# Adjacency chunks of three item tiles, and the last 16 items in one stacked matmul

### What does this kernel compute?

```python
h = item_feat @ W_item.T + b_item                       # 10000 x 128
b = layernorm(x) @ W_user.T + b_user
x = x + relu(adj @ h + b)                               # adj is 10000 x 10000, 400 MB
x = x + ffn(layernorm(x))                               # softmax gate, best of 8 experts, capacity 1563
```

### What was edited?

A chunk is now three tiles, 26 chunks a block, each one transfer of 750 KB from memory laid out chunk by chunk (6,000 bytes a partition in place of 4,000). The rings are 6 `raw`, 4 `a_hi` and 3 `a_lo`; the function `freed` says which earlier chunk held a buffer. The 16 last items are loaded three times, to partitions 0, 32 and 64 of one tile; ScalarE rounds all, VectorE replaces the second group by its low part, and `h_hi` has the high part of `h` in the first two groups and the low part in the third. One matmul over 96 partitions then does what three did. The side work between the chunks is moved to corresponding chunk numbers, and `h` of three tiles is made at a time.

```diff
-CT = 2
+CT = 3
 FULL = KT // CT
 CHUNKS = FULL + 1
-PER_ROW = 26
-RAW = 10
-SPLIT = 5
+RAW = 6
+HI = 4
+LO = 3
+STACK = 32
+RS = 3 * STACK
+ITM = 3
...
-        h_lo = sb("h_lo", [P, (KT + 1) * D], f32r)
+        h_lo = sb("h_lo", [P, KT * D], f32r)
...
-        raw_rest = sb("raw_rest", [P, U])
-        a_hi = [sb(f"a_hi{i}", [P, CT * U], f32r) for i in range(SPLIT)]
-        a_lo = [sb(f"a_lo{i}", [P, CT * U], f32r) for i in range(SPLIT)]
+        raw_rest = sb("raw_rest", [RS, U])
+        a_hi = [sb(f"a_hi{i}", [P, CT * U], f32r) for i in range(HI)]
+        a_lo = [sb(f"a_lo{i}", [P, CT * U], f32r) for i in range(LO)]
+        a_rest = sb("a_rest", [RS, U], f32r)
...
+        def freed(u, c, ring):
+
+            if c >= ring:
+                return u * CHUNKS + (c - ring + 1)
+            return u * CHUNKS + ((FULL - 1 - c) // ring * ring + c + 1 - CHUNKS)
...
                     if not (first and c < RAW):
-                        sp.wait_ge(lo_ready, u * CHUNKS + (c - RAW + 1))
-                    row, at = c * CT // PER_ROW, c * CT % PER_ROW
-                    sp.dma_start(raw[c % RAW][:], adj_main[u, row, :, at * U:(at + CT) * U]).then_inc(raw_full[c % RAW], 16)
-                    if c == 10:
+                        sp.wait_ge(lo_ready, freed(u, c, RAW))
+                    sp.dma_start(raw[c % RAW][:], adj_main[u, c]).then_inc(raw_full[c % RAW], 16)
+                    if c == 7:
...
-                        sp.dma_start(raw_rest[0:REST, :], adj_rest[u, :, :]).then_inc(rest_full, 16)
+                        for i in range(3):
+                            sp.dma_start(raw_rest[i * STACK:i * STACK + REST, :], adj_rest[u, :, :]).then_inc(rest_full, 16)
...
             def split_high(u, c):
...
-                if not (type(u) is int and u == 0 and c < SPLIT):
-                    act.wait_ge(chunk_done, u * CHUNKS + (c - SPLIT + 1))
-                nc.scalar.activation(a_hi[c % SPLIT][:, 0:tiles(c) * U], source(c), ACT.Copy).then_inc(hi_ready, 1)
+                loads = (FULL - c % RAW - 1) // RAW + 1
+                act.wait_ge(raw_full[c % RAW], (u * loads + (c // RAW + 1)) * 16)
+                if not (type(u) is int and u == 0 and c < HI):
+                    act.wait_ge(chunk_done, freed(u, c, HI))
+                nc.scalar.activation(a_hi[c % HI][:], raw[c % RAW][:], ACT.Copy).then_inc(hi_ready, 1)
+
+            def round_rest(u):
+                act.wait_ge(rest_full, (u + 1) * 48)
+                if not (type(u) is int and u == 0):
+                    act.wait_ge(chunk_done, u * CHUNKS)
+                nc.scalar.activation(a_rest[:], raw_rest[:], ACT.Copy).then_inc(hi_ready, 1)
...
             def split_low(u, c):
                 dve.wait_ge(hi_ready, u * CHUNKS + (c + 1))
-                n = tiles(c) * U
-                nc.vector.tensor_tensor(a_lo[c % SPLIT][:, 0:n], source(c), a_hi[c % SPLIT][:, 0:n].bitcast(f32),
+                if not (type(u) is int and u == 0 and c < LO):
+                    dve.wait_ge(chunk_done, freed(u, c, LO))
+                nc.vector.tensor_tensor(a_lo[c % LO][:], raw[c % RAW][:], a_hi[c % HI][:].bitcast(f32),
                                         ALU.subtract).then_inc(lo_ready, 1)
+
+            def lower_rest(u):
+
+                dve.wait_ge(hi_ready, (u + 1) * CHUNKS)
+                low = a_rest[STACK:2 * STACK, :]
+                nc.vector.tensor_tensor(low, raw_rest[STACK:2 * STACK, :], low.bitcast(f32), ALU.subtract).then_inc(lo_ready, 1)
...
-                    if c == 2:
+                    if c == 1:
                         stats_1(u, par)
...
-                        if c == 32:
+                        if c == 23:
                             place(u - 1)
...
+            def rest_product(u, par):
+
+                if type(u) is int and u == 0:
+                    pe.wait_ge(hlo_ready, CHUNKS)
+                pe.wait_ge(lo_ready, (u + 1) * CHUNKS)
+                nc.tensor.matmul(acc[par][:], h_hi[0:RS, KT * D:], a_rest[:], start=False, stop=True).then_inc(chunk_done, 1)
...
-                        if c == 30:
+                        if c == 22:
                             count(u - 1)
```

More of the change, by code:

```diff
@@ L46 @@
 IDENT, TRI, ONES, REV, EOFF, TOK0, CONST_W = 0, 128, 256, 384, 416, 448, 452
-WIT, WUT, BITEM, ITREST, GATEW, GATEB, BUSER, B1, B2, WEIGHT_W = 0, 128, 256, 384, 400, 408, 440, 441, 473, 481
+WIT, WUT, BITEM, ITREST, GATEW, GATEB, BUSER, B1, B2, WEIGHT_W = 0, 128, 256, 384, 480, 488, 520, 521, 553, 561
 def build(nc, adj_main, adj_rest, x, item_t, const, weights, w1, w2, out):
@@ L80, in stream @@
         h_hi = sb("h_hi", [P, (KT + 1) * D], f32r)
-        h_lo = sb("h_lo", [P, (KT + 1) * D], f32r)
+        h_lo = sb("h_lo", [P, KT * D], f32r)
         raw = [sb(f"raw{i}", [P, CT * U]) for i in range(RAW)]
-        raw_rest = sb("raw_rest", [P, U])
-        a_hi = [sb(f"a_hi{i}", [P, CT * U], f32r) for i in range(SPLIT)]
-        a_lo = [sb(f"a_lo{i}", [P, CT * U], f32r) for i in range(SPLIT)]
-        itm = [sb(f"itm{i}", [P, CT * P]) for i in range(4)]
+        raw_rest = sb("raw_rest", [RS, U])
+        a_hi = [sb(f"a_hi{i}", [P, CT * U], f32r) for i in range(HI)]
+        a_lo = [sb(f"a_lo{i}", [P, CT * U], f32r) for i in range(LO)]
+        a_rest = sb("a_rest", [RS, U], f32r)
+        itm = [sb(f"itm{i}", [P, CT * P]) for i in range(ITM)]
         fill = sb("fill", [ROWS, W])
@@ L133, in stream @@
         rest_full = sem("rest_full")
-        itm_full = [sem(f"itm_full{i}") for i in range(4)]
+        itm_full = [sem(f"itm_full{i}") for i in range(ITM)]
         x_full = [sem(f"x_full{i}") for i in range(2)]
@@ L175, in load_item @@
             def load_item(c):
-                if c >= 4:
-                    sp.wait_ge(h_made, c - 3)
-                sp.dma_start(itm[c % 4][:], item_t[:, c * CT * P:(c + 1) * CT * P]).then_inc(itm_full[c % 4], 16)
+                if c >= ITM:
+                    sp.wait_ge(h_made, c - ITM + 1)
+                sp.dma_start(itm[c % ITM][:], item_t[:, c * CT * P:(c + 1) * CT * P]).then_inc(itm_full[c % ITM], 16)
             def body(u, par):
@@ L196, in body @@
                             sp.wait_ge(lo_ready, u * CHUNKS)
-                        sp.dma_start(raw_rest[0:REST, :], adj_rest[u, :, :]).then_inc(rest_full, 16)
-                    if c == 6 and not (type(u) is int and u < 2):
+                        for i in range(3):
+                            sp.dma_start(raw_rest[i * STACK:i * STACK + REST, :], adj_rest[u, :, :]).then_inc(rest_full, 16)
+                    if c == 4 and not (type(u) is int and u < 2):
                         store_x1(u - 2)
-                    if first and c % 4 == 3 and c // 4 < E:
-                        if c == 3:
+                    if first and c % 3 == 2 and c // 3 < E:
+                        if c == 2:
                             sp.wait_ge(fill_set, 2)
-                        sp.dma_start(slots_v[c // 4], fill[:].unsqueeze(1).to_broadcast([ROWS, BLOCKS, W])).then_inc(filled, 16)
+                        sp.dma_start(slots_v[c // 3], fill[:].unsqueeze(1).to_broadcast([ROWS, BLOCKS, W])).then_inc(filled, 16)
             def store_x1(v):
@@ L227, in h_high @@
                 act.wait_ge(h_made, c + 1)
-                rows, n, at = (P, CT * D, c * CT * D) if c < FULL else (REST, D, KT * D)
+                rows, n, at = (P, CT * D, c * CT * D) if c < FULL else (RS, D, KT * D)
                 nc.scalar.activation(h_hi[0:rows, at:at + n], ps_h[c % 2][0:rows, 0:n], ACT.Copy).then_inc(hhi_ready, 1)
             def split_high(u, c):
[L232 to L236, removed]
-                if not (type(u) is int and u == 0 and c < SPLIT):
-                    act.wait_ge(chunk_done, u * CHUNKS + (c - SPLIT + 1))
-                nc.scalar.activation(a_hi[c % SPLIT][:, 0:tiles(c) * U], source(c), ACT.Copy).then_inc(hi_ready, 1)
+                loads = (FULL - c % RAW - 1) // RAW + 1
[8 more added lines that the diff above has]
+                nc.scalar.activation(a_rest[:], raw_rest[:], ACT.Copy).then_inc(hi_ready, 1)
             def relu(v, par):
@@ L272, in body @@
                 first = type(u) is int and u == 0
-                for c in range(CHUNKS):
+                for c in range(FULL):
                     split_high(u, c)
-                    if first and c + 1 < CHUNKS:
+                    if first:
                         h_high(c + 1)
@@ L278, in body @@
                         relu(u - 1, 1 - par)
-                    if c == 13:
+                    if c == 10:
                         std_1(u)
@@ L282, in body @@
                             std_2(u - 1)
-                    if c == 23:
+                    if c == 18:
                         copy_xn1t(u)
-                    if c == 20 and not first:
+                    if c == 16 and not first:
                         copy_xn2t(u - 1)
-                    if c == 26 and not first:
+                    if c == 19 and not first:
                         exp_(u - 1)
```

(94 more changed lines are left out.)

### What did one profiled run look like?

One profiled execution on the slowest core, in us unless ns is written; L12 is line 12 of the kernel. 1 busy time (PEld: TensorE's weight loads), 2 busy tenths in 40 slices (PEclk: granted clock), 3 DMA queues, 4 the chain that ended last, 5 costly groups with the idle time before them and its releaser, 6 DMA issues. The chain is left out here.

```text
span 1479.3 us, 24595 instructions
## 1 busy us (share of the span) xinstructions
PE 1374.6 (93%) x6570; PEld 1150.7 (78%) x6570; DVE 1240.8 (84%) x2185; ACT 1059.6 (72%) x1353; POOL 271.7 (18%) x196
## 2 busy tenths in 40 slices
PE   6889999999999999999899999999999992889982
PEld 5778888888888888888788888888888881779872
DVE  4659999999999899999798999999999982678861
ACT  3547777787787777777677778777778771879860
POOL 0000201101001011011110110110110102268885
PEclk9999999999999999999999999999999996899995
DMA  9999999899999999999989989989989971545530
GB/s 283 290 309 394 332 383 356 325 398 337 341 389 333 344 384 332 349 384 324 344 324 367 368 334 384 354 332 401 335 336 402 332 295 47 136 125 162 162 104 21
DMA packets 162413, 453.09 MB, mean 306 GB/s; under 512 B 22147, under 2 KB 54942, under 8 KB 162340
## 3 DMA queue, kind: packets, MB, share of 16 engines
q1 hardware_dynamic: 152356, 444.33, 83.7%
q0 software_dynamic: 9984, 8.04, 1.9%
HBM read 428.15 MB, written 27.82 MB: 308 GB/s over the span
## 5 line engine op out<-in xcount | busy, mean ns | idle before, releaser
L239 ACT ACTIVATE a_hi<-raw 128x1000 fp32r<-128x1000 f32 x780 | 795.8, 1040 | 199.2 <-PE acc L515 160.3
L323 DVE TENSOR_TENSOR a_lo<-raw,a_hi 128x1000 fp32r<-128x1000 f32 x780 | 892.6, 1193 | 34.2 <-ACT a_hi L239 24.9
L513 PE MATMUL acc<-a_hi,h_hi 128*128 128x500 f32 x1580 | 638.8, 404 | 9.7 <-DVE a_lo L323 9.7
L514 PE MATMUL acc<-a_lo,h_hi 128*128 128x500 f32 x1580 | 615.4, 390 | 0.0
L515 PE MATMUL acc<-a_hi,h_lo 128*128 128x500 f32 x1580 | 615.4, 389 | 0.0
L513 PEld LDWEIGHTS acc<-a_hi,h_hi 128*128 128x128 f32 x1580 | 298.5, 189 | 81.4 <-DVE a_lo L323 22.3
L515 PEld LDWEIGHTS acc<-a_hi,h_lo 128*128 128x128 f32 x1580 | 297.9, 189 | 62.6
L514 PEld LDWEIGHTS acc<-a_lo,h_hi 128*128 128x128 f32 x1580 | 298.7, 189 | 57.7 <-issue 4.4
L588 POOL DMA_INDIRECT slots<-pay,slot_i x80 | 129.7, 1622 | 1120.2 <-DVE slot_i L437 919.8
L972 POOL DMA_INDIRECT out<-res,natr x112 | 141.8, 1266 | 75.0 <-DVE res L860 46.6
L760 ACT ACTIVATE hr<-ps,wgt 128x336 f32<-128x336 f32 (+1 forms) x128 | 68.0, 602 | 12.8 <-PE ps L924 7.4
(11 more groups left out here) (105 smaller groups left out, 991.9 us busy)
## 6 DMA issues: line engine op xcount, KB each, us to landing
raw<-adj_main SPq DMA_DIRECT2D x780, 500.0 KB, 7.4
slots<-fill SPq DMA_DIRECT2D x8, 808.5 KB, 12.9
natr<-slots SPq DMA_DIRECT2D x8, 808.5 KB
natx<-slots SPq DMA_DIRECT2D x7, 808.5 KB
xin<-x_in SPq DMA_DIRECT2D x20, 250.0 KB
itm<-item_t SPq DMA_DIRECT2D x39, 128.0 KB, 7.9
y_all<-yt SPq DMA_DIRECT2D x16, 224.0 KB
out<-pay SPq DMA_DIRECT2D x12, 250.0 KB
```

The source lines that it names most:

```text
L239: nc.scalar.activation(a_hi[c % SPLIT][:, 0:tiles(c) * U], source(c), ACT.Copy).then_inc(hi_ready, 1)
L323: nc.vector.tensor_tensor(a_lo[c % SPLIT][:, 0:n], source(c), a_hi[c % SPLIT][:, 0:n].bitcast(f32), ALU.subtract).then_inc(lo_ready, 1)
L513: nc.tensor.matmul(acc[par][:], wh, hi, start=(t == 0), stop=False)
L514: nc.tensor.matmul(acc[par][:], wh, lo, start=False, stop=False)
```

### How long did it take before?

| | |
|---|---|
| time, median of 3 runs | 1481.99 us (1480.62 to 1485.81) |
| span of the profiled execution | 1479.3 us |
| TensorE matmuls busy | 1374.6 us (93%) |
| VectorE busy | 1240.8 us (84%) |
| ScalarE busy | 1059.6 us (72%) |
| transfers of the adjacency (500 KB) | 780, median 7.4 us to landing |
| mean rate of DMA | 306 GB/s |

### What was expected?

TensorE was taken to set the pace, with DMA engines at a share of 0.94. 3.5 + 0.5 - 0.5 - 0.44 = 3.1 us a block, 19 times 58 us: 1482 + 58 = 1540, less a few: 1536 us, range 1508 to 1560.

### What happened to the run time?

The edit cost 8.8% of the run time.

The changed kernel took 1612.38 us (median of 4 runs, 1610.89 to 1614.06), the kernel before 1481.3 us on the same chip (4 runs, 1479.03 to 1485.81). The ratio is 1.0882, 95% interval 1.0864 to 1.0899: 131 us slower. The profiled execution has a span of 1609.1 us.

What follows compares the result with a forecast made beforehand.

Steps and rivals of the forecast that it cites:

- Direction and place: Whole kernel: slower, chance 0.90, because rings of 6, 4 and 3 do not divide 26 chunks and break between blocks.
- The time from the late issue to the first product: Block boundary: new chunk lands in 4.5 us, cast about 1.5 us, subtraction 1.7 us; 7.7 us in all.
- the gap behind load 0: Block boundary: TensorE has 4.2 us of work left against 7.7 us, so it idles 3.5 us at each of 19 boundaries.
- the statistics: Start of next block, behind the split of chunk 1: with no lead they should cost some 0.5 us.
- the shallower rings: Stream stage, rings of 6, 4 and 3: only their break between blocks was priced; no term for depth.
- the routing steps: Side work on VectorE between chunks: the forecast gave no term for them.
- can't win that back: Block boundary: the DMA engines idle as well, and at a share of 0.94 cannot recover that time.
- The saving of 9 us: Last items of each block: two of three matmuls removed, 0.44 us a block, 9 us in 20 blocks.
- old waits: Each block: of old waits of about 1 us, perhaps 0.5 us vanish in the boundary gap.

### Why the prediction failed

**The main cause.** Load 0 of each block goes into the buffer that chunk 24 of the block before has used (of chunks 0 to 25), and so can't be issued before that chunk is split; all later loads queue behind it. From the load of `xin` to load 0 SyncE issued nothing for about 13 us (0.6 or 2.8 us before), and at the boundary read the DMA engines were nearly idle for 8 us. Putting this one wait into the kernel before, with its small chunks and deep ring, took it from 1482.2 to 1562.8 us, +81 us. Taking it out of the changed kernel, by another order of the same six buffers, gave back 70 of the 131 us, and 79 us with the other two rings spread as well. So the break at the block boundary is worth about 80 us. The other 51 us are there with all rings spread too, and are only in part assigned (below).

**Direction and place: right.** The prediction said slower, because 26 chunks in rings of 6, 4 and 3 break the order of reuse at the block boundary. The trace and these runs bear that out.

**The time from the late issue to the first product: right.** It was estimated at 7.7 us. At the boundary read it is 7.5 us: split at 624.16, issued at 624.33, cast begun at 628.33, subtracted at 631.63 us. TensorE waited 2.5 us for it, where the prediction had 3.5 us.

**What the sum left out: the step that failed.** The prediction summed up 3.1 us a block and came to 1536 us; the block grew by 6.4 us. The sum had the gap behind load 0 as its main cost (3.5 us, and 0.5 us for the statistics), and put the shallower rings and the routing steps at nothing. The runs give three parts in its place:

- The gap was short by a little: 3.5 us a boundary in the sum, 4.2 us by the late wait alone in the kernel before, 81 us where the sum had 67 (3.5 us at 19 boundaries). The hole in the issues was 13.8 and 8.4 us in turn in that run and about 13 us at each boundary of the changed kernel, so 4.2 is rather too low for the latter. What it is made of was not as said. TensorE did not lose it in one wait: in the changed kernel it waited 80 times in the 15.5 blocks from 200 to 1200 us, 78.0 us in all, 5.0 us a block. The loads behind load 0 came late as well, with the DMA engines at a share of 1.0 for 36 us. The prediction said that these engines "can't win that back", but had no term for the later waits.
- With all three rings spread the kernel still took 1533.5 us, 51 us over the one before, or 2.5 us a block (60.6 against 58.1 us). The sum had nothing for this. It is the larger miss.
- The saving of 9 us did not show.

**How much an idle transfer costs.** The added idle DMA time did not become block time in full. Idle DMA time is the block less its share of busy time. The late wait alone, in the kernel before, added 6.5 us of it (2.3 to 8.8) and 4.4 us of block; spreading the rings of the changed kernel took away 6.1 us of it (9.7 to 3.6) and 3.9 us of block. Both are about two thirds. That the whole change added 7.4 us of idle DMA time and 6.4 us of block is no proof of a full price, since part of the 6.4 us has other causes.

The waits of TensorE for the low part, and of VectorE for the count (see the side work below), in the changed kernel from 200 to 1200 us (total, times, longest):

```profile
PE acc L530 <- DVE a_lo L334: 78.0, 80, 3.0
DVE before L435 <- PE ps_l L576: 36.8, 15, 2.5
```

**Depth: a term put at nothing.** A buffer of the new ring is used again every 6 x 2.03 = 12.2 us (nine matmuls of 0.226 us a chunk); less 3.2 us for cast and subtraction that leaves 9.0 us for a load. Before it was 10 x 1.35 = 13.5 less 2.24, or 11.3 us. The kernel before with 8 buffers for 10, which leaves 8.6 us, took 19 us more. That is an estimate for the new ring and not a measurement of it: its loads are 750 KB and not 500.

**The side work.** The prediction had 0.5 us a block for the statistics. It took off 0.5 us of old waits, which it put at about 1 us a block; the trace of the kernel before has 0.5 us in all (TensorE idle for 9.6 of 1100 us). It had nothing for the routing steps, which in the new places start with one chunk in hand. Doing the matmuls that count the routed rows one chunk earlier, in the kernel with all rings spread, gave 9 us. In the changed kernel this side work also delays load 0: VectorE stood for 2.45 us until those matmuls were done (36.8 us in 15 blocks), and began to split chunk 24 at 622.44 us, though its cast had ended at 618.52 us and chunk 23 was split at 619.02 us. So up to 3.4 of the 13 us come from the routing steps before it; no run took this apart.

**The two matmuls saved: mis-sized.** They were booked as 0.44 us a block, 9 us. With only the last 16 items stacked, in the kernel before, it took 1486.0 us against 1482.2: nothing of the saving showed. This nets the two matmuls against two more small loads a block, and why it comes out at nothing is open.

**The clock.** From 100 to 1200 us the mean granted clock is 0.98 in the changed kernel and 1.00 before, and 1.00 again with the rings spread. Before there was one dip in that stretch (0.67 from 710 to 720 us). In the changed kernel the dips stand behind the gaps, as here:

```profile
360.00:370.00 10.00, 9.36 (x44) 7.54 (x43) 7.01 (x12) 3.42 (x3) 0.00 (x0) 1.00 0.08 19
370.00:380.00 10.00, 7.31 (x27) 5.21 (x26) 7.14 (x20) 4.54 (x4) 6.01 (x4) 0.88 0.98 365
```

Behind an empty queue (DMA share 0.08) TensorE was busy for 7.31 of 10 us and the mean was 0.88, so part of that stretch ran at 1.2 and not at 2.4 GHz. The Trainium skill ("TensorE: Matmul & The Clock Gate", "What's actually happening") says that the throttled state is the default and activity releases it; the trace agrees, as the clock fell where TensorE had stood idle. This is a second price of an idle TensorE which the sum left out. It is not the main one: 0.02 of 1100 us is 22 us, an estimate from above that takes TensorE to have had work all the time, and the late wait alone cost 81 us with the mean at 1.00. No run separates it from the rest of the changed kernel's time.

**What stays open.** With all rings spread and the earlier count the kernel is still 41 us over the one before. Depth is worth 19 us by the run with 8 buffers, if it adds up. The other 20 or so are not assigned: the coarser chunk (a buffer of 750 KB comes free all at once) was not tried apart from the depth.

The Trainium skill ("Perfetto Trace Analysis", "Optimization Strategy") says that the same gap repeating on an engine that should be saturated can mean that there isn't enough SBUF or PSUM for the next tile, and names buffer count and tile sizes. This trace agrees in part: the gap repeats every block, but 70 us went by giving the same six buffers in another order.

### What carries over to other kernels?

When the number of chunks in a repeated block changes, check that each ring's order of reuse runs on over the boundary: write down for the first few loads which chunk last held the buffer, and how long before the end of the block that chunk is released. If the transfers are busy nearly all the time (here a share of 0.96), don't price a hole in them by the one gap that it leaves on the compute engine; its full length is the upper bound, and here two thirds of it came through. Then price what is left when the hole is gone. The slack of a ring is its time round less the time a buffer is held; count that in microseconds, not in buffers or bytes.

### What did the runs show of the hardware?

Rows of 6,000 bytes a partition moved no faster than rows of 4,000: with the DMA engines at a share of 1.02 the kernel after moved 419 GB/s (652 to 656 us), and the kernel before 417 GB/s, in this stretch of its trace:

```profile
600.00:604.00 4.00, 4.00 (x19) 3.30 (x19) 3.96 (x10) 3.45 (x5) 0.00 (x0) 1.00 1.02 417
```

The Trainium skill ("Perfetto Trace Analysis", "DMA Optimizations") says that batching small transfers into larger ones, 2 KB to 4 or 8 KB for instance, can improve throughput a great deal; between 4,000 and 6,000 bytes this case shows nothing of that.

An even ring did not bring the old rate back, though: with all rings spread the DMA engines had a share of 0.94 and moved 340 GB/s, before 0.96 and 356 GB/s. Per unit of share that is 362 against 371 GB/s, and 376 in the changed kernel (320 at 0.85). So the share is time busy and not a rate, and a block does not have the same busy DMA time in every kernel: 57.0 us with all rings spread, 55.8 before, 54.8 in the changed kernel. No run says why.
